# Output projections moved into two attentions, and a dense layer run as one pipeline of split products

## What was changed

`project_out` and `decoded_mlp` are gone. `attention` keeps its output in SBUF (two batches of it) and has no loop any more: 18 bodies are written out. Body u (6 to 17) also handles tile n = u - 6 of the output: two transposes on PE, a copy on ACT, two fp32 products by `Wo` on PE, and an add on DVE; `ps_tr` holds these too, so the turns of the maxima and of the output now wait for that add. POOL adds one tile's bias per body. The last four tiles come after the bodies. `att0` norms batch 0 for the dense layer, `att1` norms all four batches for the routing, three of them before its last tile.

All codes are loaded by three transfers at the start of `qkv0`, and `att0` unpacks 384 words a row per unit on DVE, in place, between its maxima; it also decodes two of the twelve pieces, which are now all split in high and low parts. The other ten are decoded in the first ten steps of the dense layer's first chunk.

The dense layer runs 64 steps without a break: gate and up of step m, then the down products of step m - 1. These are now 12 F32R products of 256 columns per step, over four banks that collect the sum of a chunk. ACT makes the high part of the step's inner values and DVE the low part. The next chunk is normed at step 10 and turned after steps 11 and 12.

```diff
 def attention(...):
-        def loop(eng, body):
-            for u in range(-1, SLOTS):
-                body(Unit(0, u))
-            with eng.Fori(1, UNITS // SLOTS - 1) as t:
-                for c in range(SLOTS):
-                    body(Unit(t, c))
...
+        def loop(body):
...
         def _(pe):
             def turn_maxima(u):
...
+                if beside(u.n - LAG):
+                    pe.wait_ge(added, u.n - LAG + 1)
...
+            def turn_attention(n):
...
+                for k in range(KD):
+                    ins = pe.transpose(ps_turned(n)[:, k * P:(k + 1) * P],
+                                       att[:, n // CT % 2, n % CT, k * P:(k + 1) * P], ident[:, :])
+                ins.then_inc(att_turned, 1)
...
+                for k in range(KD):
+                    ins = pe.matmul(ps_projected(n), att_t[n % 2][:, k, :], w[:, k, :], start=k == 0, stop=k == KD - 1)
+                ins.then_inc(projected, 1)
...
         def _(dve):
...
             def body(u):
-                maxima(u, 3)
+                decoding = codes and u.exists()
+                maxima(u, 3, 0, 2)
+                if decoding:
+                    codes.join(dve, u.n, both, mag)
+                maxima(u, 3, 2)
                 split_maxima(u)
-                for step in range(3):
-                    maxima(u.plus(1), step)
+                norm(u)
+                maxima(u.plus(1), 0)
+                if beside(u.n - LAG):
+                    add(u.n - LAG)
+                maxima(u.plus(1), 1, 0, 1)
+                if decoding:
+                    codes.separate(dve, both, mag)
+                maxima(u.plus(1), 1, 1)
+                maxima(u.plus(1), 2)
                 normalize(u.plus(-2))
+                if decoding:
+                    codes.put(dve, u.n, both, mag)
+                if piece_at(u, 2) is not None:
+                    decoder.low(dve, piece_at(u, 2))
+                spread(u.n - LAG)
...
-def project_out(nc, tag, x_sb, ident, wo, bo, att_dram, decoder=None, n_decoded=0, xn_all=None):
...
 def mlp(...):
...
         def _(act):
+            def step(c, m):
+                n, q = c * NM + m, m % RING
+                for piece in decoding(c, m):
+                    decoder.convert(act, piece)
+                    if piece > n_decoded:
+                        decoder.high(act, piece - 1)
...
+                act.activation(gs[:, n % 2, :], ps_gu[:, gate_bank(n), :], ACT.Gelu_apprx_tanh).then_inc(acted, 1)
+                act.wait_ge(gated, n + 1)
+                act.activation(inner_high[:, q, :], inner[:, q, :], ACT.Copy).then_inc(inner_high_done, 1)
...
         def _(pe):
+            def down(c, m):
+                n, q = c * NM + m, m % RING
+                pe.wait_ge(inner_ready, n + 1)
...
+                for i in range(CT):
+                    cols = slice(i * P, (i + 1) * P)
+                    products = [(inner_high, high), (inner_high, low), (inner_low, high)]
+                    for j, (a, b) in enumerate(products):
+                        ins = pe.matmul(ps_y[:, i, 0:D], a[:, q, cols], b, start=m == 0 and j == 0,
+                                        stop=m == NM - 1 and j == len(products) - 1)
...
+            for c in range(NCH):
+                for m in range(NM):
+                    gate_up(c, m)
+                    if m:
+                        down(c, m - 1)
```

More of the change, by code:

```diff
@@ L360, in plus, with __init__ @@
+class Unit:
+    def __init__(self, n):
+        self.n = n
+        self.slot, self.turn = n % SLOTS, n // SLOTS
+        self.batch, self.g = n // 4, n % 4
     def plus(self, d):
[L361 removed]
+        return Unit(self.n + d)
     def exists(self):
[L364 to L368 removed]
+        return 0 <= self.n < UNITS
@@ L374, in attention @@
+def attention(nc, tag, x_sb, ident, ident_bf, mask_q, q_dram, k_dram, v_dram, wo, bo,
+              heads, pitch, causal, parts, scale, normed, codes=None, decoder=None, n_decoded=0):
     hu = heads * UF // D
@@ L688, in body, with maxima @@
                 exps(v, 3)
-            loop(act, body)
+                if piece_at(u, 0) is not None:
+                    decoder.convert(act, piece_at(u, 0))
+                if piece_at(u, 1) is not None:
+                    decoder.high(act, piece_at(u, 1))
+            loop(body)
+            roots(Unit(UNITS + 2))
+            for n in range(BESIDE, NTT):
+                copy_attention(n)
+            roots(Unit(UNITS + 2 + CT))
         @block.vector
         def _(dve):
-            def maxima(u, step):
+            def maxima(u, step, first=0, until=None):
                 if not u.exists():
@@ L858, in mlp @@
-def mlp(nc, tag, x_sb, ident, w_gate, w_up, w_down, sizes, func, on_sync=None, on_gpsimd=None,
-        decoder=None, n_decoded=0, first=None, split=False):
-    nm = len(sizes)
-    starts = [sum(sizes[:m]) for m in range(nm)]
+NM = MLP // P
+RING = 4
+NORM_AT = NM - 6
+def mlp(nc, tag, x_sb, ident, xn, decoder, n_decoded):
+    turn_at = {NORM_AT + 1: 0, NORM_AT + 2: 1}
     with ExitStack() as ctx:
@@ new lines, in _ @@
+            for k in range(KD):
+                low_part(0, k)
+            for c in range(NCH):
+                for m in range(NM):
+                    step(c, m)
+                    if c == 0 and m == decoder.n - n_decoded - 1:
+                        decoder.low(dve, decoder.n - 1)
+                    if c and m == 0:
+                        add_output(c - 1)
+                    if c + 1 < NCH:
+                        if m == NORM_AT:
+                            norm(c + 1)
+                        if m in turn_at:
+                            low_part(c + 1, turn_at[m])
@@ L964, in _ @@
+            add_output(NCH - 1)
         @block.scalar
         def _(act):
[L966 to L984 removed]
@@ L1128 @@
+            for k in range(KD):
+                turn(0, k)
+            for c in range(NCH):
+                for m in range(NM):
+                    gate_up(c, m)
+                    if m:
+                        down(c, m - 1)
+                    elif c:
+                        down(c - 1, NM - 1)
+                    if m in turn_at and c + 1 < NCH:
+                        turn(c + 1, turn_at[m])
+            down(NCH - 1, NM - 1)
 NE = 64
```

730 lines of the change are left out of this document (352 added, 378 removed).

## What the kernel has to compute

```python
x = x + attn0(layernorm(x))       # x: 4 x 512 x 256 f32; 16 heads of 16, causal; (...) @ Wo + bo
x = x + dense(layernorm(x))       # 256 -> 2 x 2048 -> 256, weights as 4-bit codes with scales
x = x + attn1(layernorm(x))       # 4 heads of 64, not causal; (...) @ Wo + bo
x = x + experts(layernorm(x))     # 64 experts, the 6 best, and two shared ones

def dense(xt):                    # dequant: NVFP4_LUT[code] * scale of its block of 32
    gate = xt @ dequant(gate_W).T ; up = xt @ dequant(up_W).T
    return (gelu_tanh(gate) * up) @ dequant(down_W).T
```

## The kernel as it stood

| what | us |
| --- | --- |
| median of 3 runs (lowest, highest) | 1530.19 (1529.62, 1530.28) |
| profiled execution, its own time | 1528.76 |
| its span | 1526.6 |
| PE, DVE, POOL, ACT busy in the span | 1281.5, 769.7, 501.9, 378.8 |

### One profiled run, no edit

How to read it: one execution, slowest core, us unless ns; L and a number is a source line. 1 busy time by engine, 2 the same in 40 slices (tenths; PEclk the granted TensorE clock), 3 DMA queues, 4 the chain that set the end, 5 groups by cost and what they waited for, 6 DMA issues and landing times. The chain is left out here.

```text
span 1526.6 us, 22713 instructions
## 1 busy us (share of the span) xinstructions
PE 1281.5 (84%) x6092; PEld 896.7 (59%) x6092; DVE 769.7 (50%) x2105; ACT 378.8 (25%) x746; POOL 501.9 (33%) x602
## 2 busy tenths in 40 slices
PE   3859999955789999988699967965999999999960
PEld 2435555544578888874355545544766777776640
DVE  6746666446832221216344435796544445554437
ACT  1205555523312121202133322111222222222210
POOL 0042222342210000000100020196777777777730
PEclk9968999978999999998799989987999999999985
DMA  2698889141100000004644320105999999999949
GB/s 88 221 199 119 119 124 129 29 128 48 62 1 0 1 0 0 0 15 149 211 132 133 97 76 31 62 1 167 308 296 288 286 293 290 303 298 285 250 142 345
DMA packets 151179, 218.58 MB, mean 143 GB/s; under 512 B 43974, under 2 KB 80826, under 8 KB 151111
## 3 DMA queue, kind: packets, MB, share of 16 engines
q1 hardware_dynamic: 123175, 170.41, 41.8%
q0 software_dynamic: 15264, 34.78, 8.1%
q10 hardware_dynamic: 12672, 12.58, 2.4%
HBM read 173.11 MB, written 52.50 MB: 148 GB/s over the span
## 5 line engine op out<-in xcount | busy, mean ns | idle before, releaser
L1715 PE MATMUL experts_ps_gu<-experts_wgu,experts_xt 128*128 128x352 f32 x636 | 221.0, 470 | 12.3 <-DMA experts_wgu<-L_ffn_w_gate_up 7.9
L701 DVE TENSOR_REDUCE att_mx<-att_ps 128x1 f32<-128x512 f32 (+3 forms) x240 | 151.8, 654 | 134.6 <-PE att_ps L568 67.2
L564 PE MATMUL att_ps<-att_ks,att_qs 96*128 96x512 f32 (+4 forms) x384 | 158.3, 479 | 29.8 <-DMA att_ks<-k_parts 27.6
L1842 POOL DMA_INDIRECT y_parts<-experts_y,moe_target x159 | 161.6, 1017 | 61.4 <-issue 32.6
L1836 POOL DMA_INDIRECT experts_x<-x_rows,moe_source x159 | 157.2, 989 | 61.6 <-issue 52.5
L1736 PE MATMUL experts_ps_y<-experts_wd,experts_ht 96*128 96x256 f32 x636 | 163.4, 379 | 0.0
L1715 PEld LDWEIGHTS experts_ps_gu<-experts_wgu,experts_xt 128*128 128x128 f32 x636 | 114.4, 190 | 75.0 <-ACT experts_xt L1758 23.6
L661 ACT ACTIVATE att_pt<-att_ps 128x1024 f32<-128x1024 f32 (+3 forms) x160 | 121.9, 765 | 136.3 <-PE att_ps L586 135.4
L1758 ACT ACTIVATE experts_xt<-experts_ps_x 128x256 f32<-128x256 f32 x159 | 61.1, 384 | 353.6 <-PE experts_ps_x L1704 353.6
L1789 DVE COPY experts_ht<-experts_ps_h 96x256 f32<-96x256 f32 x159 | 66.9, 421 | 142.1 <-PE experts_ps_h L1725 142.1
L564 PEld LDWEIGHTS att_ps<-att_ks,att_qs 96*128 96x128 f32 (+1 forms) x384 | 79.2, 209 | 93.9 <-issue 61.0
(11 more groups left out here) (213 smaller groups left out, 2069.6 us busy)
## 6 DMA issues: line engine op xcount, KB each, us to landing
experts_wgu<-L_ffn_w_gate_up SPq DMA_DIRECT2D x159, 352.0 KB, 7.8
experts_wd<-L_ffn_w_down SPq DMA_DIRECT2D x159, 176.0 KB
att_qs<-q_parts SPq DMA_DIRECT2D x112, 128.0 KB, 2.9
att_ks<-k_parts SPq DMA_DIRECT2D x112, 128.0 KB, 3.0
combine_got<-y_parts ACTq DMA_DIRECT2D x24, 512.0 KB, 8.8
q_parts<-qkv_hi SPq DMA_DIRECT2D x8, 512.0 KB, 2.9
q_parts<-qkv_lo SPq DMA_DIRECT2D x8, 512.0 KB, 3.7
k_parts<-qkv_hi SPq DMA_DIRECT2D x8, 512.0 KB, 2.8
```

Of the source, the lines that this page charges most:

```text
L564: ins = pe.matmul(out, qs[a][z][0:rows_a, h, i * P:(i + 1) * P], ks[a][z][0:rows_a, h, 0:width(i)], start=a == 0, stop=a == last_part and ...
L701: dve.tensor_reduce(mx[:, hs[0]:hs[-1] + 1, i], ps_1[:, (u.c * ng + g) % 2, 0:len(hs) * width(i)] .rearrange("p (h w) -> p h w", h=len(hs) ...
L1715: ins = pe.matmul(ps_gu[:, u.bank, 0:2 * FE], xt[:, u.bank, k, :], wgu[u.slot][:, k, :], start=k == 0, stop=k == KD - 1)
L1842: pool.indirect_dma_start(out=parts_dram[:, :], out_offset=bass.IndirectOffsetOnAxis(ap=target[:, n:n + 1], axis=0), in_=y[n % L][:, :], i ...
```

## Expected

PE was taken to lead every stage, nearly idle between stages. Terms -46.4 + 23.3 - 17.3 + 20.3 - 25.8 = -45.9 from 1528.76 give 1482.9, with 1.4 for the median 1484 us; own range 1468 to 1500, with rivals 1452 to 1515.

## On the chip

Run time went down by 3.3%.

The changed kernel takes 1479.86 us (median of 4 runs, 1472.41 to 1485.32), the kernel before 1529.90 beside it: 0.967 of it, 95% interval 0.962 to 0.972. Forecast were 1484. The profiled execution took 1485.07, its span is 1483.2.

A forecast was written before the change was run, and what follows sets the result against it.

The forecast's parts named there:

- Seams: Between attentions and next stages: first falls from 58.56 to 12.2 us (-46.4), second from 41.60 to 15.8 (-25.8).
- First attention: Whole stage: tiles 12.9, unpacking 5, norm 5 and decoding 3, less 2.6 for the loop, make it 23.3 us longer.
- A tile: Attention bodies 6 to 17: each output tile costs PE 1.17 us, eleven counted, +12.9 (0 to 14).
- Two pieces decoded: First attention: conversions on ACT and two low parts on DVE cost +3 us (0 to 7).
- the norm: First attention, body 10: batch 0's norm, with table loads on ACT and work on DVE, costs +5 us (0 to 8).
- Rival 2: First attention and first dense chunk: DVE and POOL collide over their shared port, +27 us, total 1511; chance 0.18.
- Dense layer: Plain steps take 4.2 us, a plain chunk 70.2, the first chunk 87.2; together -17.3 us (0 to -22).
- the ring: First dense chunk, ten decoding steps: a conversion waits for the low part of the piece before last, 6.2 us per step.
- Rival 1: Dense layer down products: weight loads are exposed, adding 0.126 us per pair, +97 us, total 1581; chance 0.06.
- Second attention: Stage: tiles +12.9, loop -2.6, two norms at 5 each, no decoding; +20.3 us (5 to 28).
- Rival 3: Attentions: PE's additions fit into its existing waits and norms hide, total 1448 to 1460, taken as 1456; chance 0.17.
- Rival 4: Attentions: maxima's turn waits 1.5 us for the add in 24 bodies, +36; chunk 0 gains nothing, +7; total 1527; chance 0.03.

The follow-up runs named there:

- the tail experiment: All 16 tiles projected after the last body of each attention, no projection or norm between bodies, against the changed kernel; 1490.50 us, 0.970 of the kernel before.
- the scaling in four: POOL's scaling of the first attention's two pieces cut into four instructions of 128x256, against the changed kernel; first attention 230.7 us.
- the kernel with all three edits: Third value buffer, DVE's scaling of the two pieces and norms taken apart over the bodies, against the changed kernel; 1459.86 us, 0.954 of the kernel before.

## Review

### Why the prediction was right, point by point

**Seams.** Right in size: 12.0 against 12.2, and 15.0 against 15.8. What the tail experiment adds: in the second attention all of the gain beyond the loop's hangs on the tiles between the scores; in the first most of it comes without them, and the prediction's list of what fills that seam (storing, loading, 16 tiles, a norm) leaves out the decoding of four pieces, behind which the adds stood.

**First attention.** The sum was off by 3, its terms by more. A tile cost 0.8 per body (12.58 - 11.77) instead of 1.17: 8 over ten bodies, where eleven tiles had been put at 12.9. Unpacking cost 0.15 per body, 2.4 instead of 5. Writing out the loop brought 3.9, not 2.6, and not by the spacing of the units from which the 2.6 was read. The mis-sized steps are "Two pieces decoded: ... +3 (0 to 7)" and the norm, +5 (0 to 8), which measured 7.4. The pieces measured 9.2 in bodies 6 and 8 (16.08 and 18.25 against 12.58), beyond the bound, and 1.3 more for the second low part in body 10 (13.90 against 12.58). Most of the 9.2 needs both the pieces and the unpacking: it falls to 0.6 without the unpacking (12.70 and 12.76 against 12.44 there), and with the scaling on DVE to 1.3, with 0.8 more in each of bodies 7 and 9. Both steps failed in the same way: the work itself was priced, not that a maximum behind it comes late, that PE waits for it, and that the granted clock falls near that wait. That the sum came out within 3 is luck: the errors had both signs.

**Rival 2**, DVE and POOL in each other's way, was thus half right: it happened, twice in the first attention, through an instruction that waited for POOL's whole one; but in the first chunk the low parts took 1.22 every time, since POOL's scaling was over by then; with the third buffer the two met, and it was POOL's that took longer (3.0). The Trainium skill, "SBUF — State Buffer", "Terms", says the loser of that lock waits the whole instruction out: 2.57 behind 2.53, and 0.94 behind a quarter, agree; maxima, which read PSUM, ran beside the same scaling at their usual 1.29 a pair.

**Dense layer.** A plain chunk takes 70.08 (forecast 70.2), a decoding step 5.83 (6.2); the ring was the one that the prediction names, and a third buffer gave 4.2 per step. The first chunk before, which the prediction puts at 93.95, took 94.37 (366.86 to 461.23): it subtracted from the start of the last add.

**Rival 1** did not happen. The pair from which the forecast took its 0.12 was of another kind (the second product had 96 rows and 128 columns), but the down products themselves also follow each other at 0.12, each with a load of its own over the same rows:

```profile
635.48 0.28 PE L1178 MATMUL mlp_ps_y<-dense_high,mlp_inner_high 128*128 128x256 f32 x1
635.60 0.28 PE L1178 MATMUL mlp_ps_y<-dense_low,mlp_inner_high 128*128 128x256 f32 x1
635.72 0.28 PE L1178 MATMUL mlp_ps_y<-dense_high,mlp_inner_low 128*128 128x256 f32 x1
```

**Second attention.** +14.0 instead of +20.3: a tile cost 1.08 (8.66 against 7.58), near the forecast, but a norm only 1.5 (10.18) where 5 was taken over from the first; there is no unpacking on DVE there, which may be why; no run tests it. A further 2.4 that the prediction has at nothing stands in the first body (8.41 between the first two copies instead of 5.96): the loads of `Wo` and the bias are now issued there ahead of those of the maxima, for which PE waits 2.16 instead of 1.11. Rival 3 (PE had the room) explains only 0.1 to 0.35 us per tile. **Rival 4** did not happen: PE's turns of the maxima waited for the add 0.4 us in the whole first attention.

### What to carry to other kernels

Before a gain is put down to a dropped trip through DRAM, look at what else left the seam with it: here the second seam lost almost nothing (41.6 to 40.4) until the tiles lay between the scores, and the first had also held decoding. Where work is put between steps that PE waits for, price the wait that it can cause and the clock near it, not only its own time, and keep DVE's and POOL's elementwise work on SBUF apart in time. When an engine shows the same short wait in every step of a pipeline, count the buffers of the ring that it waits on.

### What the hardware showed unasked

In the changed kernel waits of PE of 1.94 and 2.35 us went with bodies that were 3.5 and 5.7 us longer, since the granted clock lay at 0.50 for 3.4 us of body 6, where a score product took 0.68 instead of 0.41. With the scaling in four, waits of up to 1.06 us left it at 1.00. But in the kernel with all three edits it fell in body 9 too (0.80 over the body), where no wait was over 0.40, with one of 1.43 in the body before. What brings it down is therefore not settled by these runs. A code stage that nobody touched, the experts, varied by 15 us between programs; what sets that stays open.
